# A recommender tower on one core: G's products in one row of sixteen, with x's turning and the lookups at other places

## The chip, the cores and the metric

The kernel runs on one core of a Trainium2 chip. The metric is the device time of one execution in microseconds (us). Before the change three runs took 365.39, 366.17 and 366.68 us, a median of 366.17.

The engines are PE (matrix products, with its weight loads PEld), ACT (ScalarE), DVE (VectorE), POOL (GpSimd) and SP (which issues DMAs). Each works through a list of its own in order; semaphores join the lists.

## The reference, cut to what matters

```
e = stack(tbl_f[ids[:, f]] for f in range(39))            # 512 examples x 39 fields x 16
x1 = einsum('bid,bjd,ijh->bhd', e, e,  W0)                # 128 rows for each example
x2 = einsum('bid,bjd,ijh->bhd', e, x1, W1)
z  = concat(x1.sum(-1), x2.sum(-1))                       # 512 x 256
h  = relu(concat(z, dense_ctx) @ W_top1 + b_top1)         # 512
h  = relu(h @ W_top2 + b_top2)                            # 256
y  = h @ W_top3
```

All is float32. Since x2 is only summed over d, the kernel forms G[b, i, j] = sum over d of e[b, i, d] x1[b, j, d] and then multiplies G by W1.

## The kernel before

**Tiling.** The 512 examples go in 4 chunks c of 128, a chunk in 4 blocks of 32, so there are 16 blocks k = 0 to 15. The first factor's 780 pairs of fields make 7 tiles t = 0 to 6 a block, six of 128 rows and a last one of 96 rows with the remaining 12 pairs in three copies; n = 7k + t counts the 112 tiles. A tile has 512 columns (32 examples x 16).

**A tile's way.** PE selects the two fields of each pair by a product with a 0/1 matrix (`select_pair`, L455), ACT squares the sum (`square`, L1022), ACT (t = 0, 2, 4, 6) or DVE (t = 1, 3, 5) rounds it (`round_hi`, L1027, L854), DVE forms the low rest (`take_lo`, L864), and PE adds three products of high and low parts to x1's bank (`layer1`, L479, L481, L482; only one product for t = 6). At its step n PE runs `select_pair(n)` and `layer1(n - 4)`; ACT runs `square(n)` and `round_hi(n - 1)`; DVE runs `round_hi(n - 1)` and `take_lo(n - 2)`.

**A block's way.** `turn_x(k)` (L463) brings the block's x into a layout by example, `spread_x` (L878, DVE) spreads it over a block diagonal, `xblk`. When x1's bank is whole, ACT copies it (`keep_x1h`, L1042), PE turns it (`turn_x1`, L491), ACT copies the turned form (`keep_x1`, L1048). Then `contract_d(k, pair)` (L512) forms G: for each of two pairs four products of 64 rows, each two instructions in float32, two at a time on the halves of the rows into two banks: a row of eight in the trace. ACT and DVE each copy one half of G (`keep_g`, L1052, L884). PE's step calls, with m = n - 4 and u = m mod 7: `turn_x(k)` at t = 0; `turn_x1` of the block before m's at u = 0, so t = 4; `contract_d` of the block before m's at u = 3 and u = 6, so at t = 0 and t = 3 of block k for G of block k - 2. DVE and ACT copy G at t = 1 and t = 4. DVE spreads x at t = 2. ACT copies x1 at t = 3 behind the rounding of tile 2.

**A chunk's way.** `layer2` (L542) multiplies G by W1, 39 products, spread over the tiles of blocks 4 and 5 (chunk 0), 10 and 11, 14 and 15, and the end. The perceptron (`mlp1` L553, `mlp2` L580, `mlp3` L590) of chunks 0 and 1 runs in blocks 8 and 9, 12 and 13, the others' at the end. Fields of small tables are looked up by one-hot products. For chunk 0 that is done in the head, 158 us long; for the later chunks in parts of four fields (3, 2 and 2 parts, `look_up_later`, L522), 20 products each in rows of 8, 8 and 4 at t = 6, 0 and 1, into x1's other bank; their one-hot rows are made by `later_one_hot` (L846, DVE), the results taken by `keep_looked_later` (L1150, ACT), `pick_later` (L816, DVE) and `words`. `spread_later` (L532) brings ids into place. In the last block of a chunk ACT and DVE split the next chunk's x in three parts (`split_first` L1009, `split_second` L1015, `split_rest` L768, `split_lo` L774) at t = 4, 5 and 6; then PE turns them (`turn`, L445).

**The seam.** Between blocks 3 and 4 (`seam`, L594) PE finishes block 3 and its G before chunk 1 starts: the last four tiles' `layer1`, G 2, `turn_x1(3)`, G 3 and the turning of chunk 1. `ended(k)` is true for k = 3 alone. At the end, G 15's two pairs follow each other directly, the second pair into `misc_bank` and x1's bank.

## Time and profile before

| | |
|---|---|
| runs | 365.39, 366.17, 366.68 us; median 366.17 |
| the profiled execution | 366.74 us, its span 364.9 us |
| PE busy | 228.8 us, 63% |
| DVE busy | 165.0 us, 45% |
| ACT busy | 159.1 us, 44% |
| POOL busy | 97.9 us, 27% |

The profile is one execution, and times in it count from its first instruction. "Busy" is the union of an engine's instructions; PE's and the weight loads' overlap. In a timeline a row stands for one instruction or for several alike in a row (x8), with what ended the idle time before it in brackets. PE's products overlap: the time that one takes from PE is the distance to the start of the next. DVE's and ACT's rows overlap by 0.05 to 0.15 us as well. The page's view by slices shows the first 40% of the span with PE nearly idle and the rest with PE busy in 8 or 9 tenths of most slices.

### The profile page before, as it was taken

How to read it: one execution, taken by the hardware profiler on the slowest of the kernel's cores; microseconds unless marked ns; L12 is line 12 of the kernel's file. 1: busy time of each engine (PE TensorE's matmuls, PEld its weight loads, DVE VectorE, ACT ScalarE, POOL GpSimd, SP SyncE). 2: the span in 40 equal slices, each digit the busy share in tenths (PEclk: the TensorE clock that was granted, in tenths of full speed). 3: DMA queues.
4: the chain of work that ended last, by engine and by line, in shares of the span. 5: the costliest groups of instructions: out<-in, count | busy, mean ns of one | idle time of the engine just before them, and what ended most of it. 6: DMA issues, size and time to landing. Idle time of an engine off the chain costs nothing.

```text
span 364.9 us, 4707 instructions
## 1 busy us (share of the span) xinstructions
PE 228.8 (63%) x1673; PEld 175.6 (48%) x1673; DVE 165.0 (45%) x333; ACT 159.1 (44%) x307; POOL 97.9 (27%) x107
## 2 busy tenths in 40 slices
PE   4310001000100001889998999989999999999997
PEld 4200000000000000746675887668688877788896
DVE  4350000000000010589897867989784867745411
ACT  4600000000000030488887756986855877766411
POOL 5777777777777730000000000000000000000000
PEclk9555555555555555699999999999999999999999
DMA  6810000000001000009110000000000000000000
GB/s 176 251 14 7 7 8 7 6 6 7 6 6 7 7 4 0 0 15 299 45 41 2 1 2 1 2 0 3 1 2 2 0 3 0 3 0 2 0 2 0
DMA packets 7834, 8.61 MB, mean 24 GB/s; under 512 B 2759, under 2 KB 5420, under 8 KB 7812
## 3 DMA queue, kind: packets, MB, share of 16 engines
q1 hardware_dynamic: 4516, 7.48, 7.2%
q0 software_dynamic: 3296, 0.85, 2.7%
q8 instruction: 13, 0.21, 0.3%
q14 instruction: 9, 0.07, 0.1%
HBM read 8.32 MB, written 0.00 MB: 23 GB/s over the span
## 4 chain that ended last, share of the span: by engine, by line
PE 50%; issue 34%; ACT 6%; DVE 6%; another core or an unknown queue 3%; DMA 1%; ACTq 0%; DVEq 0%
PE turn_bank L542 10%; PE g_bank L512 5%; PE pair_bank L455 5%; PE x_bank L479 5%; PE x_bank L482 4%; PE x_bank L481 4%; DVE onehot L791 2%; PE x_bank L522 2%; ACT prod_hi L1027 2%; PE turn_bank L580 2%; PE g_bank L706 2%; PE x_bank L491 2%; DVE prod_lo L864 1%; PE turn_bank L553 1%
## 5 line engine op out<-in xcount | busy, mean ns | idle before, releaser
L430 POOL DMA_INDIRECT emb<-tbl,ids_sb x103 | 97.7, 948 | 33.5 <-issue 31.1
L1022 ACT ACTIVATE prod<-pair_bank 128x512 f32<-128x512 f32 (+1 forms) x112 | 66.1, 600 | 43.0 <-PE pair_bank L455 38.1
L864 DVE TENSOR_TENSOR prod_lo<-prod,prod_hi 128x512 fp32r<-128x512 f32 x96 | 65.2, 687 | 2.6
L479 PE MATMUL x_bank<-prod_hi,pair_w_hi 128*128 128x512 f32 (+1 forms) x112 | 63.3, 565 | 2.1 <-DVE prod_lo L864 1.9
L1142 ACT ACTIVATE looked<-pair_bank 128x192 f32<-128x192 f32 x2 | 0.6, 328 | 114.3 <-remote 114.3
L808 DVE COPY_PREDICATED looked<-odd,pair_bank 128x192 f32<-128x192 int32 x2 | 0.6, 370 | 103.3 <-issue 103.3
L455 PE MATMUL pair_bank<-x,sel 117*128 117x512 bf16 (+1 forms) x112 | 42.7, 383 | 0.9 <-ACT x L1004 0.7
L542 PE MATMUL turn_bank<-g_sb,w_sb 128*128 128x128 f32 x312 | 42.3, 278 | 0.0
L542 PEld LDWEIGHTS turn_bank<-g_sb,w_sb 128*128 128x128 f32 x312 | 39.4, 191 | 3.0 <-issue 1.2
L1027 ACT ACTIVATE prod_hi<-prod 128x512 fp32r<-128x512 f32 x64 | 40.0, 625 | 0.1
L482 PE MATMUL x_bank<-prod_hi,pair_w_lo 128*128 128x512 f32 x96 | 38.1, 397 | 0.0
L481 PE MATMUL x_bank<-prod_lo,pair_w_hi 128*128 128x512 f32 x96 | 37.9, 395 | 0.0
L706 PE MATMUL g_bank<-tab_parts,onehot 125*128 125x96 bf16 x36 | 6.8, 256 | 49.2 <-issue 49.2
L706 PE MATMUL turn_bank<-tab_parts,onehot 125*128 125x96 bf16 x20 | 4.7, 237 | 47.0 <-issue 47.0
L854 DVE CAST prod_hi<-prod 128x512 fp32r<-128x512 f32 x48 | 20.4, 425 | 19.4 <-ACT prod L1022 18.8
L706 PEld LDWEIGHTS g_bank<-tab_parts,onehot 125*128 125x128 bf16 x36 | 3.6, 122 | 51.8 <-issue 51.8
L706 PEld LDWEIGHTS turn_bank<-tab_parts,onehot 125*128 125x128 bf16 x20 | 2.1, 105 | 49.7 <-issue 49.7
L512 PE MATMUL g_bank<-xblk,x_t 64*128 64x160 f32 x248 | 25.2, 322 | 0.7 <-ACT x_t L1048 0.7
L479 PEld LDWEIGHTS x_bank<-prod_hi,pair_w_hi 128*128 128x128 f32 (+1 forms) x112 | 21.7, 193 | 6.3 <-DVE prod_lo L864 3.3
L706 PE MATMUL pair_bank<-tab_parts,onehot 125*128 125x96 bf16 x40 | 5.6, 265 | 28.7 <-issue 27.6
L512 PEld LDWEIGHTS g_bank<-xblk,x_t 64*128 64x128 f32 x248 | 17.8, 186 | 7.1 <-issue 5.6
L482 PEld LDWEIGHTS x_bank<-prod_hi,pair_w_lo 128*128 128x128 f32 x96 | 18.0, 188 | 4.3
(143 smaller groups left out, 326.7 us busy)
## 6 DMA issues: line engine op xcount, KB each, us to landing
emb<-tbl,ids_sb POOLq DMA_INDIRECT x103
tab<-small SPq DMA_DIRECT2D x2, 560.0 KB
wt<-w_top SPq DMA_DIRECT2D x2, 512.0 KB, 4.5
tab<-small SPq DMA_DIRECT2D x1, 504.0 KB
wa<-pair_w_a SPq DMA_DIRECT2D x1, 448.0 KB
wb<-pair_w_b SPq DMA_DIRECT2D x1, 448.0 KB
wtd<-w_dense SPq DMA_DIRECT2D x1, 256.0 KB
dense_sb<-dense_t SPq DMA_DIRECT2D x1, 256.0 KB
```

The source lines that it names most:

```text
L430: pool.indirect_dma_start(out=emb[:, at:at + D], out_offset=None, in_=tables[f], in_offset=bass.IndirectOffsetOnAxis(ap=ids_sb[:, c * M + ...
L455: pe.matmul(pair_bank[n % 2][0:ROWS[t], :], sel[:, t, 0:ROWS[t]], block_rows(k), start=True, stop=True).then_inc(pair_sel, 1)
L479: mm = pe.matmul(x1_banks[k % 2][:, :], pair_w_hi[p, t, :], hi(n), start=(t == 0), stop=(t == FULL))
L481: pe.matmul(x1_banks[k % 2][:, :], pair_w_hi[p, t, :], lo(n), start=False, stop=False)
L482: mm = pe.matmul(x1_banks[k % 2][:, :], pair_w_lo[p, t, :], hi(n), start=False, stop=False)
L512: mm = pe.matmul(g_out(k, pair, half)[:, at * QC:(at + 1) * QC], x1_t[rows, g * H:(g + 1) * H], xblk[rows, k % XBUFS, g, :, :].rearrange(" ...
L542: mm = pe.matmul(turn_bank[:, 0:CH], w1_sb[:, i, :], g_sb[:, c % 2, i, :], start=(i == 0), stop=(i == M - 1))
L706: mm = pe.matmul(bank[:, f * 2 * E:(f + 1) * 2 * E], onehot[n][:, r, first + f, :], rows.rearrange("p r q d -> p (r q d)"), start=(r == 0 ...
L854: dve.tensor_copy(hi(n), prod[0:ROWS[t], n % RING, :]).then_inc(hi_dve, 1)
L864: dve.tensor_tensor(lo(n), prod[rows, n % RING, :], prod_hi[rows, n % RING2, :], ALU.subtract).then_inc(lo_done, 1)
L1022: act.activation(prod[0:ROWS[t], n % RING, :], pair_bank[n % 2][0:ROWS[t], :], ACT.Square).then_inc(sq_done, 1)
L1027: act.activation(hi(n), prod[0:ROWS[n % NT], n % RING, :], ACT.Copy).then_inc(hi_act, 1)
```

## The change

- G of a block (but block 3's) is formed in one row: `contract_d(k, 0)` and `contract_d(k, 1)` directly behind each other at u = 4, so t = 1. The second pair goes to `misc_bank` and x1's bank instead of G's banks. In the seam the row of G 2 stands behind tile 25's products. DVE and ACT copy both pairs at t = 2.
- `turn_x(k)` runs at t = 4 instead of t = 0 (and not in the seam), `spread_x` at t = 5 instead of t = 2.
- At t = 3 ACT copies x1 before it rounds tile 2.
- Each part's 20 lookup products run in one row at t = 4, ahead of `turn_x1`, into G's two banks (two fields each). The copy and the pick follow at t = 5 in two halves each. The one-hot rows are made at the tiles from 6 to 2 ahead of the row, those of the first part at the very start.
- The buffer of later ids holds 24 instead of 28; the last four overwrite the first when the first three parts' one-hot rows are done. The last spreading of ids moves from t = 3 of block 1 to t = 3 of block 2.

```diff
-G_AT = (3, 6)
+G_AT = 4
+G_KEPT = 2
+XT_AT = 4
+SPREAD_AT = 5
...
-LATE_AT = (NT + 1, NT + 3)
+LATE_AT = (NT + 1, 2 * NT + 3)
+IDS_HELD = 24
+LOOK_AT = 4
...
-        later_ids = sb("later_ids", [SP, SLOTS, CH], F16)
+        later_ids = sb("later_ids", [SP, IDS_HELD, CH], F16)
...
-        def later_bank(part):
-            return x1_banks[(part + 1) % 2]
+        def look_step(c, part):
+            return ((c - 1) * NB + part + (c > 1 and PARTS[c] < 3)) * NT + LOOK_AT
+        def look_at(n):
+            return [(c, part) for c in range(1, NCH) for part in range(PARTS[c]) if look_step(c, part) == n]
+        def looks_ahead_of(n):
+            return sum(look_step(c, part) < n for c in range(1, NCH) for part in range(PARTS[c]))
+        def hot_at(n):
+            return [(c, part, r) for c in range(1, NCH) for part in range(PARTS[c]) for r in range(HOT)
+                    if max(look_step(c, part) - 6 + r, (c - 1) * NB * NT) == n]
+        def later_cols(f):
+            return g_bank[f // 2][:, f % 2 * 2 * E:(f % 2 + 1) * 2 * E]
+        def later_rows(half, row):
+            return looked_rows(g_bank[half], 2, row)
...
             if k == K - 1 and pair == 1:
                 return (turned_x1(k) if half else misc_bank)[:, 0:2 * QC]
+            if pair == 1 and not ended(k):
+                return x1_banks[k % 2][:, 0:2 * QC] if half else misc_bank[:, QC:3 * QC]
             return g_bank[half][:, 0:2 * QC]
...
+                kept = 2 * (c * NB - (1 if c in SEAMS else 2))
+                if c and part == 0:
+                    pe.wait_ge(g_dve, kept)
+                if c and part == 1:
+                    pe.wait_ge(g_act, kept)
...
                 pe.wait_ge(x3_b, k // NB + 1)
+                wait(pe, g_act, 2 * (k - 1))
                 for g in range(NG):
...
                     wait(pe, x1_done, k - 1)
+                    wait(pe, g_dve, 2 * (k - 1))
                     if k == 1:
                         pe.wait_ge(dense_act, 2)
-                    c, j = divmod(k, NB)
-                    if c + 1 < NCH and 1 <= j <= PARTS[c + 1]:
-                        pe.wait_ge(picked, picks(c + 1, j - 1))
...
                 pe.wait_ge(x1_kept, k + 1)
+                if k == K - 1:
+                    pe.wait_ge(g_dve, 2 * k)
...
                 if pair == 0:
                     pe.wait_ge(x1_done, k + 1)
-                    pe.wait_ge(xblk_done, k + 1)
-                if k == K - 1 and pair == 1:
+                    pe.wait_ge(xblk_done, k + 1 if ended(k) else min(k + 2, K))
+                    pe.wait_ge(picked, len(SETS) + looks_ahead_of((k + (1 if ended(k) else 2)) * NT))
+                    wait(pe, g_act, 2 * k)
+                    wait(pe, g_dve, 2 * k)
+                elif k == K - 1:
                     pe.wait_ge(x1_done, K + 1)
-                else:
-                    wait(pe, g_act, 2 * k + pair)
-                    wait(pe, g_dve, 2 * k + pair)
+                elif ended(k):
+                    pe.wait_ge(g_act, 2 * k + 1)
+                    pe.wait_ge(g_dve, 2 * k + 1)
...
-            def look_up_later(c, part, r0, r1):
-                for r in range(r0, r1):
+            def look_up_later(c, part):
+                pe.wait_ge(picked, len(SETS) + nth(c, part))
+                pe.wait_ge(dense_dve, 2)
+                k = look_step(c, part) // NT
+                kept = 2 * k if k and ended(k - 1) else 2 * (k - 1)
+                wait(pe, g_act, kept)
+                wait(pe, g_dve, kept)
+                for r in range(HOT):
                     pe.wait_ge(later_hot_done, HOT * nth(c, part) + r + 1)
                     for f in range(LATER):
                         rows = tab_parts[part // 2][:, LATER * (part % 2) + f, 2 * r:2 * r + 2, :, :]
-                        mm = pe.matmul(later_bank(part)[:, f * 2 * E:(f + 1) * 2 * E], later_hot[:, r, f, :],
-                                       rows.rearrange("p r q d -> p (r q d)"), start=(r == 0 and f == 0),
-                                       stop=(r == HOT - 1 and f == LATER - 1))
+                        mm = pe.matmul(later_cols(f), later_hot[:, r, f, :],
+                                       rows.rearrange("p r q d -> p (r q d)"), start=(r == 0 and f % 2 == 0),
+                                       stop=(r == HOT - 1 and f % 2 == 1))
...
                 for m in range(n - LAG1, n):
                     layer1(m)
-                    if m % NT in G_AT:
-                        contract_d(k - 2, G_AT.index(m % NT))
+                    if m % NT == G_AT:
+                        contract_d(k - 2, 0)
+                        contract_d(k - 2, 1)
...
                 select_pair(n + 1)
-                turn_x(k)
                 layer2(c - 1, 0, 4)
...
-                if t == 0 and n < TILES:
+                if t == XT_AT and n < TILES:
                     turn_x(n // NT)
+                for part in look_at(n):
+                    look_up_later(*part)
                 if u == 0 and k >= 1 and not ended(k - 1):
                     turn_x1(k - 1)
-                if u in G_AT and k >= 1 and not ended(k - 1):
-                    contract_d(k - 1, G_AT.index(u))
+                if u == G_AT and k >= 1 and not ended(k - 1):
+                    contract_d(k - 1, 0)
+                    contract_d(k - 1, 1)
                 if n >= TILES:
...
                     spread_later(HEAD_SLOTS // 8 + LATE_AT.index(n), turn_bank)
-                if c + 1 < NCH:
-                    if j < PARTS[c + 1] and t == NT - 1:
-                        wait(pe, x1_done, n // NT)
-                        look_up_later(c + 1, j, 0, 2)
-                    if 1 <= j <= PARTS[c + 1] and t < 2:
-                        look_up_later(c + 1, j - 1, 2 * t + 2, min(2 * t + 4, HOT))
...
                 dve.wait_ge(looked_ok, picks(c, part))
-                f0 = LATER * part
-                dve.copy_predicated(later_looked[:, f0:f0 + LATER, :, :].rearrange("b f q d -> b f (q d)"),
-                                    odd[:, c, f0:f0 + LATER].unsqueeze(2).to_broadcast([128, LATER, E]),
-                                    looked_rows(later_bank(part), LATER, 1)).then_inc(picked, 1)
+                for half in range(2):
+                    f0 = LATER * part + 2 * half
+                    last = dve.copy_predicated(later_looked[:, f0:f0 + 2, :, :].rearrange("b f q d -> b f (q d)"),
+                                               odd[:, c, f0:f0 + 2].unsqueeze(2).to_broadcast([128, 2, E]),
+                                               later_rows(half, 1))
+                last.then_inc(picked, 1)
...
                 at = HOT * nth(c, part) + r
-                s = LATER * nth(c, part)
-                dve.wait_ge(later_ids_ok, s // 8 + 1)
+                dve.wait_ge(later_ids_ok, LATER * nth(c, part) // 8 + 1)
+                s = LATER * nth(c, part) % IDS_HELD
                 wait(dve, later_row, at + 1 - HOT)
...
-                if 1 <= j <= looks and t == 2:
-                    pick_later(c + 1, j - 1)
-                if t == 2:
-                    spread_x(k)
-                if t == 1 and k >= 2 and not ended(k - 1) and not ended(k - 2):
+                for part in look_at(n - 1):
+                    pick_later(*part)
+                if t == G_KEPT and k >= 2 and not ended(k - 1) and not ended(k - 2):
                     keep_g(k - 2, 0)
+                    keep_g(k - 2, 1)
                 if j == 0 and c >= 2 and t == 4:
                     relu1(c - 2)
-                if t == 4 and k >= 2 and not ended(k - 1) and not ended(k - 2):
-                    keep_g(k - 2, 1)
-                if j < looks and t >= 2:
-                    later_one_hot(c + 1, j, t - 2)
-                if looks and j == looks and t == 3:
+                if t == SPREAD_AT:
+                    spread_x(k)
+                for part in hot_at(n):
+                    later_one_hot(*part)
+                if look_at(n - 2) and look_at(n - 2)[0][1] == looks - 1:
                     words(0, c + 1)
...
             keep_g(K - 2, 0)
+            keep_g(K - 2, 1)
             relu1(NCH - 2)
-            keep_g(K - 2, 1)
...
                 act.wait_ge(later_spread, q + 1)
                 s0, s1 = 8 * q, min(8 * q + 8, SLOTS)
+                if s1 > IDS_HELD:
+                    act.wait_ge(later_hot_done, HOT * PARTS[1])
+                    s0, s1 = s0 - IDS_HELD, s1 - IDS_HELD
                 act.activation(later_ids[:, s0:s1, :].rearrange("p w b -> p (w b)"), halved(bank)[:, 0:(s1 - s0) * CH],
                                ACT.Copy).then_inc(later_ids_ok, 1)
...
-                if t == 2 and 1 <= j <= looks:
-                    keep_looked_later(c + 1, j - 1)
-                tile(n)
+                for part in look_at(n - 1):
+                    keep_looked_later(*part)
                 if t == 3 and k >= 1 and not ended(k - 1):
+                    square(n)
                     keep_x1h(k - 1)
-                if t == 1 and k >= 2 and not ended(k - 1) and not ended(k - 2):
+                    round_hi(n - 1)
+                else:
+                    tile(n)
+                if t == G_KEPT and k >= 2 and not ended(k - 1) and not ended(k - 2):
                     keep_g(k - 2, 0)
-                if t == 4 and k >= 2 and not ended(k - 1) and not ended(k - 2):
                     keep_g(k - 2, 1)
                 if t == 5 and k >= 1 and not ended(k - 1):
...
                     if c + 1 in SEAMS:
                         round_hi(n)
                         keep_g(k - 1, 0)
+                        keep_g(k - 1, 1)
                         keep_x1h(k)
-                        keep_g(k - 1, 1)
                         keep_x1(k)
...
```

## Rows read from the trace of the kernel before

**Rows 1.** Windows of blocks 2, 6, 7: stretch, length, busy of PE, PEld, DVE, ACT.

```profile
174.61:183.98 9.37, 9.29 (x75) 6.55 (x73) 7.88 (x19) 7.67 (x17) 0.00 (x0) 1.00 0.19 58
...
222.56:231.35 8.79, 8.79 (x67) 6.20 (x64) 7.05 (x16) 7.02 (x15) 0.00 (x0) 1.00 0.01 2
231.35:244.56 13.21, 11.82 (x76) 8.14 (x76) 11.64 (x23) 12.04 (x24) 0.00 (x0) 1.00 0.00 0
```

**Rows 2.** Timeline of PE, block 7: start, us, engine, line, operation.

```profile
233.23 0.39 PE L455 MATMUL pair_bank<-x,sel 117*128 117x512 bf16 x1
...
235.14 0.58 PE L479 MATMUL x_bank<-prod_hi,pair_w_hi 96*128 96x512 f32 x1
235.65 0.81 PE L512 MATMUL g_bank<-xblk,x_t 64*128 64x160 f32 x8
236.40 0.39 PE L455 MATMUL pair_bank<-x,sel 117*128 117x512 bf16 x1
...
237.34 0.60 PE L491 MATMUL x_bank<-idf,x1h 128*128 128x128 f32 x4
```

**Rows 3.** Timeline of PE, start of block 12.

```profile
294.56 0.38 PE L455 MATMUL pair_bank<-x,sel 117*128 117x512 bf16 x1
...
295.74 0.58 PE L479 MATMUL x_bank<-prod_hi,pair_w_hi 96*128 96x512 f32 x1
296.16 0.39 PE L455 MATMUL pair_bank<-x,sel 117*128 117x512 bf16 x1
...
298.18 0.38 PE L455 MATMUL pair_bank<-x,sel 117*128 117x512 bf16 x1
...
300.25 0.65 PE L491 MATMUL x_bank<-idf,x1h 128*128 128x128 f32 x4
```

**Rows 4.** Timeline of PE, the end of block 15.

```profile
343.50 0.39 PE L479 MATMUL x_bank<-prod_hi,pair_w_hi 96*128 96x512 f32 x1
...
344.56 0.66 PE L491 MATMUL x_bank<-idf,x1h 128*128 128x128 f32 x4
...
346.94 0.81 PE L512 MATMUL g_bank<-xblk,x_t 64*128 64x160 f32 x8
347.58 0.30 PE L512 MATMUL misc_bank<-xblk,x_t 64*128 64x160 f32 x1
...
348.23 0.38 PE L590 MATMUL turn_bank<-dense_sb,wt 128*1 128x128 f32 x2
```

**Rows 5.** Waits: who waited for whom, us in total, times, longest.

```profile
PEld x_bank L522 <- ACT x_t L1048: 2.3, 5, 0.5
...
PE turn_bank L532 <- ACT later_ids L1072: 0.5, 1, 0.5
```

**Rows 6.** Timeline of PE at the seam, blocks 3 to 4.

```profile
195.22 0.50 PE L479 MATMUL x_bank<-prod_hi,pair_w_hi 128*128 128x512 f32 x1 [0.15 <-DVE prod_lo L864]
...
197.15 0.81 PE L512 MATMUL g_bank<-xblk,x_t 64*128 64x160 f32 x8
...
199.23 0.81 PE L512 MATMUL g_bank<-xblk,x_t 64*128 64x160 f32 x8 [0.69 <-ACT x_t L1048]
```

**Rows 7.** Timeline of ACT, block 7.

```profile
233.66 0.60 ACT L1022 ACTIVATE prod<-pair_bank 128x512 f32<-128x512 f32 x1 [0.66 <-PE pair_bank L455]
...
234.67 0.43 ACT L1052 ACTIVATE g_sb<-g_bank 128x320 f32<-128x320 f32 x1
...
236.03 0.62 ACT L1027 ACTIVATE prod_hi<-prod 128x512 fp32r<-128x512 f32 x1
236.54 0.59 ACT L1042 ACTIVATE x1h<-x_bank 128x512 f32<-128x512 f32 x1
```

**Rows 8.** Timeline of DVE, block 7.

```profile
235.42 0.80 DVE L878 TENSOR_TENSOR xblk<-misc_bank,own 128x624 f32<-128x624 f32 x1
...
237.07 0.69 DVE L864 TENSOR_TENSOR prod_lo<-prod,prod_hi 128x512 fp32r<-128x512 f32 x1
...
240.62 1.30 DVE L864 TENSOR_TENSOR prod_lo<-prod,prod_hi 128x512 fp32r<-128x512 f32 x2
```

More of the change, by code:

```diff
@@ L1079, in step @@
                 splits = j == 3 and c + 1 < NCH
-                looks = PARTS[c + 1] if c + 1 < NCH else 0
                 if t == 0 and j == 0 and c >= 2:
@@ L1148, in keep_looked_later @@
                 act.wait_ge(split_done, pieces(c - 1))
-                f0 = LATER * part
-                act.activation(later_looked[:, f0:f0 + LATER, :, :].rearrange("b f q d -> b f (q d)"),
-                               looked_rows(later_bank(part), LATER, 0), ACT.Copy).then_inc(looked_ok, 1)
+                for half in range(2):
+                    f0 = LATER * part + 2 * half
+                    last = act.activation(later_looked[:, f0:f0 + 2, :, :].rearrange("b f q d -> b f (q d)"),
+                                          later_rows(half, 0), ACT.Copy)
+                last.then_inc(looked_ok, 1)
             for q in range(HEAD_SLOTS // 8):
@@ L1179, in _ @@
             keep_g(K - 2, 0)
+            keep_g(K - 2, 1)
             keep_x1h(K - 1)
-            keep_g(K - 2, 1)
             keep_x1(K - 1)
```

## The prediction

> **What bounds the kernel now.** I read the page first: PE is the busiest engine, and its busy time lies almost wholly in the last 60% of the span. The first 158 us are gathers and lookups that no edit touches. I then cut the rest into the 16 blocks (32 examples, seven tiles each) with the view of windows. The reader is to see that PE is busy 8.79 of 8.79 us in block 6 and 9.29 of 9.37 in block 2, but 11.82 of 13.21 in block 7 [rows 1]. So a block takes as long as its PE work, except where a chunk ends (blocks 3, 7, 11). There ScalarE (ACT) and VectorE (DVE) split the next chunk's x, and PE waits for them: in block 7 DVE works 11.64 us, ACT 12.04. PE work that is saved counts in full in the other blocks; in these three the order of work on ACT and DVE counts.
>
> **Part 1: one row of sixteen instead of two of eight.** In the timeline of PE, a row of eight starts 0.51 us after the product of tile 6 (235.14 to 235.65) and takes 0.75 to the next selection [rows 2]; without a row that selection starts 0.42 after the product (295.74 to 296.16) [rows 3]. So entering costs 0.09. The last block already has its sixteen in one row: 346.94 to 347.58 for the first eight, 347.58 to 348.23 for the others, 1.29 together [rows 4]. Two rows now cost 2 x (0.09 + 0.75) = 1.68, one costs 0.09 + 1.29 = 1.38: 0.30 saved, I take 0.29. Fourteen blocks' G is merged (0 to 2 and 4 to 14; 3 stays split in the seam, 15 is one row already). The bounds of a row are 0 (a new pair of banks costs a new start) and 0.38 (0.09 more where layer 2 follows).
>
> The Trainium skill, "TensorE: Matmul & The Clock Gate", section "LDWEIGHTS (loading the stationary operand)", gives columns / 1.2 GHz for a weight load whatever its rows: 107 ns for 128 columns. One bare load at entry and one at exit would be an estimated 0.21 a row instead of 0.29; the seven rows that count in full would give 1.5 instead of 2.0. Where they differ the measured row decides.
>
> PE is the bound, and nothing moves into the gap, for G 0, 4, 7, 8, 11, 12 and 13 (done in blocks 2, 6, 9, 10, 13, 14, 15): 7 x 0.29 = 2.03. The other seven rows stand in places with a price of their own (parts 3 to 5).
>
> **Part 2: the lookups.** All 140 products stay; seven rows of twenty replace 21 short ones. What goes is their wait for x1's second copy at tile 6: five waits of the weight load, 2.3 us in all [rows 5], of which about half lies beside the product before. I take 1.0 (0 to 2.3). The second spreading of ids waits 0.5 us for ACT [rows 5]; put nine tiles later, it finds its ids there: 0.5. In exchange four one-hot rows stand ahead of DVE's first rounding, in a head where PE waits for DVE. I take a loss of 0.4 (0 to 1.1). The new lookups write G's banks, whose copies are issued two tiles before; that tile's PE work is their cover, and without it they would wait for one copy, 0.5. Parts 1 and 2: 2.03 + 1.0 + 0.5 - 0.4 = 3.13 gained.
>
> **Part 3: the seam (block 3 to 4).** Now G 2's first eight stand ahead of tile 25, where PE waits for a low part anyway, and the second eight (197.15) lie beside x1's copy [rows 6]. After the change all sixteen stand between tiles 25 and 26. Tile 25 still starts when DVE gives its low part (195.22). From there it is 1.93 us to x1's copy at 197.15, now with 1.38 more in it, and then 2.08 to G 3 at 199.23 through ACT's two copies and the turning, a chain that stays. DVE is lighter in block 3, since the last pick and words go to block 2; I give 0.2 back. The loss is 1.2 (-0.3 to 1.4).
>
> **Part 4: block 7.** Counted from its first selection, at 231.35. PE reaches tile 2's selection after two tiles of 0.94 (236.40 to 237.34 [rows 2]) and 1.38 for G: 3.25. A square starts 0.43 after its selection (233.23 [rows 2], 233.66 [rows 7]), here at 3.7. Behind it stand on ACT both copies of G (0.43 long [rows 7]), tile 3's square and, new, x1's copy, and only then tile 2's rounding. With starts 0.5 apart for squares and the x1 copy (236.03 to 236.54) and 0.3 for the copies of G, it starts at 5.75, where it is now at 4.68 (236.03). It takes 0.62, so DVE's low part of tile 2 can start at 6.4 instead of 5.72 (237.07) [rows 8]. What is queued behind that instruction on DVE: the two splits, the rounding and the low parts of tiles 3 to 5, and now also the spreading over the diagonal (0.80), which was done before it. One copy of G (0.43 on ACT; I take 0.5 on DVE) went ahead instead. Tile 4's low part, now at 240.62, comes 0.7 + 0.8 - 0.5 = 1.0 later, and the turning that opens chunk 2 with it: a loss of 1.0 (0 to 1.3). G 5's saving drowns in it. Block 11 has the same order under longer PE work: 0.15 lost (-0.3 to 0.6).
>
> **Part 5: blocks 8 and 12, and the tail.** In block 12 x1's turning starts 5.69 us after the first selection (294.56 to 300.25) [rows 3]. After the change the product of tile 6 loses what stood ahead of it and hid its wait for DVE. It starts between 0.25 (two selections) and 1.18 (now, 295.74); I take 0.6. Then 0.42 to the row, 1.38 - 0.09 for it, and 2.02 for the perceptron's first layer (296.16 to 298.18) bring tile 3's selection to 4.4. Selection to square 0.43, square 0.5, x1's copy 0.6: 6.0, and PE has too little other work by then. So 0.3 is lost in each, 0.6 in both (-0.6 to 0.8), with the rows of G 6 and G 10 in it. In the tail G 14's second eight now cover x1's copy: the turning starts 1.06 after the last product (343.50 to 344.56) [rows 4]. Moved ahead, they make that product 0.54 later, and the turning then needs only 0.84 behind it (0.43 and half a copy): 0.3 lost (-0.3 to 0.4).
>
> **Part 6: what costs nothing.** x's turning for the diagonal moves along PE's own line, four short products. The new waits at tile 4 are for copies of G; by the count of part 4 they end about 0.3 us before PE comes, and without that cover the four blocks with neither layer 2 nor a perceptron would lose up to 0.3 each. x1's copy ahead of the rounding is 0.5 earlier, which makes up for the row that no longer stands before the turning.
>
> **The sum.** Gains 3.13; losses 1.2 + 1.0 + 0.15 + 0.6 + 0.3 = 3.25: 0.1 lost, which is nothing. The profiled execution took 366.74 (a span of 364.9 and 1.84 around it), 0.57 above the median of 366.17. The change leaves 366.8 by that execution and, less 0.57, 366.2 by the median.
>
> **Rivals.** (A) Faster: the losses outside the seam don't arrive, because DVE and ACT take the new places in idle time. For it: block 6 leaves DVE 1.74 us free [rows 1]. Against it: in block 7 DVE has hardly a gap before its splits. Gains 3.13 and five more rows, 1.45, less 1.2: 3.4, so 362.8. Half of that way: 364.5. (B) Slower: DVE's wait behind tile 2's late rounding bites in the lookup blocks 2, 6 and 9 too. It decides once DVE's free time there is under 1.0 us. Block 2 has 9.37 - 7.88 = 1.5 [rows 1] and gets 0.5 shorter on PE, which leaves 1.0. For it: a pick and the words come on top. Against it: counted as in part 4, tile 4's low part is there just as PE asks. At block 7's price 3 x 1.0: 369.2; at half, 367.7. (C) The merge doesn't do what it says, because a wait or a change of banks inside the row eats the saving: 2.03 goes, 368.2. The last block's row speaks against it.
>
> **How the numbers follow.** No change, 366.2 (own range 365.1 to 367.3): 0.40. A in full 0.16, half of it 0.20. B 0.17, C 0.07. What a measurement of this kernel can tell from no change is 0.3%, 1.1 us. Faster is A, 0.36; slower is B and C, 0.24. The range goes from A's full time, 363.0, to 368.0, between B's two prices.
>
> **What would show it.** In the trace after: rows of sixteen in 1.29 us with 0.09 ahead (part 1); no lookup that waits for x1's copy (2); G 3 in the seam 1 us later after block 3's first selection than now (3); in block 7 the low part of tile 2 at 6.4 and of tile 4 at 10.3 (4); x1's turning in blocks 8 and 12 at 6.0 after the first selection (5). The prediction is wrong if DVE takes its later work in blocks 3 and 7 in idle time, or if block 2, 6 or 9 gets longer.

## The result, and the profile after

The changed kernel took 366.62 us (median of 37 runs, 365.51 to 370.85), the kernel before 366.04 (37 runs, 364.89 to 366.88). The runs taken together give 1.0038 of before, with a 95% interval of 1.0021 to 1.0055; the two medians alone lie only 0.16% apart. That is slower by 0.38%, a little over the 0.3% named as what can be told from no change. The median hides two groups. 23 runs lie at 365.5 to 367.0, one at 367.5, thirteen at 368.3 to 370.9; none of the 37 runs of before is above 366.9. The thirteen have a lower mean clock on TensorE (PE): 0.991 where others have 1.0, or 0.792 to 0.800 where most others have 0.803 to 0.808. So the change does two things: it leaves the sum of the work where it was, and in a third of the executions something more costs 3 us. The profiled execution, 368.84 (span 367.0), is one of these.

The mean clock has two scales because the record of the head (the first 158 us) differs. In some runs it shows 0.50 there, in others 1.00, as in this profile. But the lower level was there too. Under a recorded 1.00 throughout, fourteen products at the end of the head take 2.89 us (149.71 to 152.60) and the next fourteen of the same form 1.63 (to 154.23):

```profile
149.71 3.06 PE L754 MATMUL x_bank<-wa,touch 128*39 128x128 f32 x14
152.60 1.70 PE L754 MATMUL x_bank<-wb,touch 128*39 128x128 f32 x14
154.23 0.59 PE L599 MATMUL g_bank<-dense_sb,wtd 128*128 128x384 f32 x1
```

So a mean of 1.0, 0.995 or 0.991 counts falls of the clock behind the head alone. A mean of 0.802 to 0.804 doesn't tell: it can stand for a fall, or for a head that was longer at the lower level (the profile of before has 0.804 without a fall, a profile below 0.804 with one).

Windows of the changed kernel: blocks 2, 6 and 7 from first selection to first selection, as in [rows 1], and two stretches of 3.5 us, one in the seam and one that begins in block 7 and ends in block 8; after POOL stand the granted clock (1.00 is 2.4 GHz), the DMA share and GB/s.

```profile
173.16:182.31 9.15, 9.15 (x75) 6.66 (x74) 8.79 (x22) 8.09 (x19) 0.00 (x0) 1.00 0.42 126
193.40:196.90 3.50, 3.50 (x19) 2.75 (x19) 1.68 (x3) 0.83 (x2) 0.00 (x0) 0.51 0.00 0
223.22:232.06 8.84, 8.84 (x72) 6.36 (x72) 7.54 (x18) 7.28 (x17) 0.00 (x0) 1.00 0.01 2
232.06:247.39 15.33, 13.17 (x77) 8.94 (x76) 12.77 (x25) 11.96 (x24) 0.00 (x0) 0.91 0.00 0
244.60:248.10 3.50, 3.50 (x22) 2.61 (x20) 1.68 (x3) 1.14 (x4) 0.00 (x0) 0.51 0.00 0
```

Blocks 2 and 6 are again PE's alone. Block 7 grew from 13.21 to 15.33 us, and in the 3.5 us around its end the clock was at 0.51, close to the 1.2 GHz level; so it was in 3.5 us of the seam. I call such a stretch a fall. Before had 1.00 in both places, in block 7 [rows 1] and in block 3 with the seam:

```profile
183.98:201.81 17.83, 16.46 (x129) 11.64 (x126) 14.82 (x30) 13.98 (x28) 0.00 (x0) 1.00 0.00 1
```

PE in block 7, as [rows 2]: the last product ahead of G's row, the row, the selection of tile 2, x1's turning.

```profile
233.69 0.40 PE L513 MATMUL x_bank<-prod_hi,pair_w_lo 128*128 128x512 f32 x1
234.02 0.81 PE L548 MATMUL g_bank<-xblk,x_t 64*128 64x160 f32 x8
...
235.31 0.39 PE L487 MATMUL pair_bank<-x,sel 117*128 117x512 bf16 x1
...
238.02 0.66 PE L524 MATMUL x_bank<-idf,x1h 128*128 128x128 f32 x4
```

The row of sixteen lasts from 234.02 to 235.31, 1.29 us, and starts 0.33 after the product ahead. Without a row the next instruction starts 0.24 after such a product: 0.09 for entering, as predicted.

The seam, as [rows 6]; in brackets the idle time and what ended it.

```profile
193.36 0.75 PE L510 MATMUL x_bank<-prod_hi,pair_w_hi 128*128 128x512 f32 x1 [1.61 <-DVE prod_lo L905]
...
194.89 1.44 PE L548 MATMUL g_bank<-xblk,x_t 64*128 64x160 f32 x8
...
197.12 0.50 PE L510 MATMUL x_bank<-prod_hi,pair_w_hi 128*128 128x512 f32 x1
...
199.01 0.66 PE L524 MATMUL x_bank<-idf,x1h 128*128 128x128 f32 x4 [0.69 <-ACT x1h L1082]
200.35 0.81 PE L548 MATMUL g_bank<-xblk,x_t 64*128 64x160 f32 x8 [0.69 <-ACT x_t L1088]
```

Tile 25's product waits 1.61 us where it waited 0.15 [rows 6], since no part of G's row stands ahead of it. The row then runs mostly at 1.2 GHz: 194.89 to 197.12, 2.23 us for 1.29 at full clock. G 3 comes at 200.35.

ScalarE (ACT) in block 7, as [rows 7], then VectorE (DVE), as [rows 8]:

```profile
235.73 0.60 ACT L1062 ACTIVATE prod<-pair_bank 128x512 f32<-128x512 f32 x1 [1.03 <-PE pair_bank L487]
...
237.34 0.63 ACT L1082 ACTIVATE x1h<-x_bank 128x512 f32<-128x512 f32 x1
237.82 0.66 ACT L1067 ACTIVATE prod_hi<-prod 128x512 fp32r<-128x512 f32 x1
```

```profile
238.51 0.69 DVE L905 TENSOR_TENSOR prod_lo<-prod,prod_hi 128x512 fp32r<-128x512 f32 x1 [0.57 <-ACT prod_hi L1067]
...
240.32 0.80 DVE L919 TENSOR_TENSOR xblk<-misc_bank,own 128x624 f32<-128x624 f32 x1
...
242.32 1.29 DVE L905 TENSOR_TENSOR prod_lo<-prod,prod_hi 128x512 fp32r<-128x512 f32 x2
```

x1's copy (237.34) now stands ahead of tile 2's rounding (237.82). DVE waits 0.57 for the rounding, takes tile 2's low part at 238.51, the spreading (L919) at 240.32, and tile 4's low part at 242.32. PE at the end of block 7:

```profile
243.06 0.50 PE L510 MATMUL x_bank<-prod_hi,pair_w_hi 128*128 128x512 f32 x1 [1.63 <-DVE prod_lo L905]
...
244.44 0.58 PE L477 MATMUL x_bank<-idb,parts 128*117 128x128 bf16 x5 [0.42 <-ACT parts L1055]
```

Before, the waits in front of these two instructions were 0.91 and 0.48 us; now they are 1.63 and 0.42. The same place before:

```profile
241.38 0.50 PE L479 MATMUL x_bank<-prod_hi,pair_w_hi 128*128 128x512 f32 x1 [0.91 <-DVE prod_lo L864]
...
242.82 0.46 PE L445 MATMUL x_bank<-idb,parts 128*117 128x128 bf16 x5 [0.48 <-ACT parts L1015]
```

The start of block 12, as [rows 3], and the tail, as [rows 4]:

```profile
296.72 0.59 PE L487 MATMUL pair_bank<-x,sel 117*128 117x512 bf16 x2
...
302.64 0.66 PE L524 MATMUL x_bank<-idf,x1h 128*128 128x128 f32 x4
```

```profile
345.74 0.40 PE L510 MATMUL x_bank<-prod_hi,pair_w_hi 96*128 96x512 f32 x1
346.61 0.71 PE L524 MATMUL x_bank<-idf,x1h 128*128 128x128 f32 x4 [0.47 <-ACT x1h L1082]
```

### The profile page after: what moved, and what is told of

It is laid out like the page before. It is cut to its first block, busy times and chain, and to the rows that moved or that the text cites. A ratio compares the mean times of both kernels' runs of the same rounds, so it can differ in the third digit from the quotient of the medians.

```text
span 367.0 us, 4717 instructions
## 1 busy us (share of the span) xinstructions
PE 230.5 (63%) x1673; PEld 177.4 (48%) x1673; DVE 164.7 (45%) x340; ACT 159.3 (43%) x314; POOL 98.7 (27%) x107
## 4 chain that ended last, share of the span: by engine, by line
PE 55%; issue 36%; DVE 6%; ACT 2%; DMA 1%; DVEq 0%; ACTq 0%
PE turn_bank L585 9%; PE x_bank L510 6%; PE pair_bank L487 6%; PE x_bank L513 5%; PE x_bank L512 5%; PE g_bank L548 3%; PE misc_bank L548 2%; PE x_bank L524 2%; PE g_bank L745 2%; PE turn_bank L623 2%; PE g_bank L565 2%; PE turn_bank L596 2%; DVE prod_lo L905 1%; PE pair_bank L745 1%; PE turn_bank L745 1%
## 5 line engine op out<-in xcount | busy, mean ns | idle before, releaser
L905 DVE TENSOR_TENSOR prod_lo<-prod,prod_hi 128x512 fp32r<-128x512 f32 x96 | 64.4, 688 | 8.8 <-ACT prod_hi L1067 7.6
L512 PEld LDWEIGHTS x_bank<-prod_lo,pair_w_hi 128*128 128x128 f32 x96 | 18.6, 194 | 2.3
```

Source lines behind the costliest of these rows:

```text
L512: pe.matmul(x1_banks[k % 2][:, :], pair_w_hi[p, t, :], lo(n), start=False, stop=False)
L905: dve.tensor_tensor(lo(n), prod[rows, n % RING, :], prod_hi[rows, n % RING2, :], ALU.subtract).then_inc(lo_done, 1)
```

## The experiments

Two theories stood against each other. The waits: the new order on ACT and DVE, and the place of the seam's row, lengthen PE's waits in blocks 3 and 7, and a wait of 1.6 us brings the clock down. Or: the cost lies in the row, the banks or the lookups, and the clock falls by itself. First, the changed kernel with one thing undone each, or with the waits filled.

**The seam's row split again.**

```diff
-                    if m % NT == G_AT:
-                        contract_d(k - 2, 0)
-                        contract_d(k - 2, 1)
+                    if m % NT == 3:
+                        contract_d(k - 2, 0)
+                    if m % NT == 6:
+                        contract_d(k - 2, 1)
...
                         keep_g(k - 1, 0)
-                        keep_g(k - 1, 1)
                         keep_x1h(k)
+                        keep_g(k - 1, 1)
```

> Only the seam's row of G 2 goes back to two rows of eight (after tiles 24 and 27), with ScalarE's order there as before; all else is the changed kernel. Theory (the waits at the end of a chunk pull the granted clock down): the first row of eight fills 0.7 us of TensorE's 1.61 us wait for tile 25's low part, so the clock stays full in the seam (193.4 to 196.9), and G 3's row starts 1.2 us sooner after block 3's first selection; the wait of 1.63 us in block 7 and a fall of the clock there remain in part of the executions. Lower group of runs 365.0 (366.2 less 1.2), upper group 366.5 to 367.5. Rival 1 (the seam's place costs nothing, the time lies in the lookup blocks or in the merged rows): lower group 366.2, as the changed kernel. Rival 2 (the clock falls by itself, whatever waits): the upper group stays near 369 and as frequent as in the changed kernel (13 of 37).

Measured: 365.07 (364.06 to 366.31, 12 runs), 0.9977 of before (0.9964 to 0.9991). PE in the seam:

```profile
191.49 0.81 PE L548 MATMUL g_bank<-xblk,x_t 64*128 64x160 f32 x8
193.07 0.51 PE L510 MATMUL x_bank<-prod_hi,pair_w_hi 128*128 128x512 f32 x1 [0.76 <-DVE prod_lo L906]
...
197.01 0.54 PE L548 MATMUL g_bank<-xblk,x_t 64*128 64x160 f32 x4 [0.69 <-ACT x_t L1089]
```

The first eight products (191.49) fill half of the wait, and 0.76 is left. The clock stays at 1.00 in the seam and falls in block 7, behind a wait of 1.64 us. Windows of the seam and of the fall:

```profile
193.00:198.00 5.00, 4.24 (x31) 3.05 (x32) 3.05 (x8) 3.16 (x8) 0.00 (x0) 1.00 0.00 0
240.20:243.50 3.30, 3.18 (x21) 2.39 (x20) 1.53 (x5) 1.90 (x4) 0.00 (x0) 0.50 0.00 0
```

The mean clock shows the fall in three more runs (0.995), and one at 0.799 most likely has it too; for the others the mean doesn't tell. No second group stands apart, and no run reaches the 366.5 expected for one. The time is where the theory had its lower group, with falls in it, so the split is worth more than the 1.2 us expected: block 3 with the seam went from 18.90 (at full clock, third experiment) to 17.43.

**Tile 2 rounded first in a chunk's last block.**

```diff
                     square(n)
+                    if j == 3:
+                        round_hi(n - 1)
                     keep_x1h(k - 1)
-                    round_hi(n - 1)
+                    if j < 3:
+                        round_hi(n - 1)
```

> Only in the last block of a chunk (blocks 3, 7, 11) ScalarE rounds tile 2 ahead of x1's copy again; all else is the changed kernel. Theory: the low part of tile 2 starts 0.5 us earlier, the wait for tile 4's low part shrinks from 1.61 and 1.63 us to about 1.1 us in blocks 3 and 7, and the granted clock doesn't fall in either (before's wait of 0.91 us had no fall): no run above 367.6, lower group 365.2 to 365.7 (366.2 less 0.5 in block 7, and less up to 0.5 in the seam). Rival 1 (this order is not what delays block 7): waits and times as in the changed kernel, 366.2 and 369. Rival 2 (the clock falls by itself): the waits shrink, the lower group is 365.5, and a third of the runs still lies 2 us and more above it.

Measured: 364.75 (363.91 to 365.62, 12 runs), 0.9969 (0.9956 to 0.9983). PE in block 7:

```profile
237.13 0.66 PE L524 MATMUL x_bank<-idf,x1h 128*128 128x128 f32 x4 [0.63 <-ACT x1h L1082]
...
241.24 0.50 PE L510 MATMUL x_bank<-prod_hi,pair_w_hi 128*128 128x512 f32 x1 [0.90 <-DVE prod_lo L905]
```

The wait is 0.90, as before the change. The profile shows no fall, nor do the two runs with a mean of 1.0, and no run lies above 365.62. The median is 0.45 under the lowest time expected; block 11 gained 0.45 too, which I hadn't counted. The price stands in the first row: x1's turning now waits 0.63 for x1's copy, in a place where PE would have waited later anyway.

**The two waits filled**, with the low parts as late as in the changed kernel.

```diff
+FILL = 6
...
+            def fill(times, kept, looks):
+                pe.wait_ge(picked, len(SETS) + looks)
+                pe.wait_ge(g_act, kept)
+                pe.wait_ge(g_dve, kept)
+                for _ in range(times):
+                    pe.matmul(g_bank[0][:, :], sel[:, 0, :], block_rows(0),
+                              start=True, stop=True)
...
+                    if m == n - 3:
+                        fill(FILL, 2 * (k - 2), looks_ahead_of(n))
                     layer1(m)
...
                     layer1(m)
+                    if n == 8 * NT:
+                        fill(FILL, 2 * 6, looks_ahead_of(n))
                     layer1(m + 1)
```

> The changed kernel with six products of 512 columns, whose result nothing reads, put on TensorE ahead of tile 4's products in blocks 3 and 7 (1.3 us of work in waits of 1.61 and 1.63 us); nothing else changes, and no low part comes earlier or later. Theory (these waits pull the clock down, the fall makes the upper group): the granted clock stays full from the head's end to the tail, all runs lie in one group at 366.0 to 366.8, none above 367.6. Rival 2 (the clock falls by itself, or for what comes later, such as the transposes at the turn): a third of the runs still near 369. Rival 3 (the upper group is not the clock but late low parts): the fillers change nothing, a third near 369 with the clock full.

Measured: 365.79 (364.99 to 366.72, 12 runs), 0.9994 (0.9980 to 1.0007). The fillers in block 7, and windows of the seam and of block 7:

```profile
239.07 1.47 PE L523 MATMUL g_bank<-x,sel 117*128 117x512 bf16 x6
240.90 0.50 PE L511 MATMUL x_bank<-prod_hi,pair_w_hi 128*128 128x512 f32 x1 [0.36 <-DVE prod_lo L919]
```

```profile
193.00:198.00 5.00, 3.78 (x27) 2.45 (x26) 2.59 (x6) 2.17 (x6) 0.00 (x0) 1.00 0.01 3
229.85:244.03 14.18, 13.27 (x82) 8.49 (x82) 12.30 (x25) 12.00 (x24) 0.00 (x0) 1.00 0.00 0
```

The clock is 1.00 in both places. Nothing came earlier, only the idle time was filled, and the upper group is gone: no run lies above 366.72, and more than half lie below the 366.0 expected. This run also gives the change's order at full clock, which the next section uses.

**Each wait by itself**: the fillers in the seam alone, then in block 7 alone.

> The changed kernel with the six idle products only in the seam's wait of 1.61 us; the wait of 1.63 us in block 7 stays open. Theory 1 (each long wait can bring the granted clock down by itself): no fall in the seam, a fall in block 7 in some executions: a lower group near 365.8, the time with fillers in both waits, and an upper group 1.1 to 1.4 us above it. Theory 2 (a fall in block 7 needs the one in the seam before it, since the changed kernel's runs show both or none): no fall at all, all runs near 365.8.

> The changed kernel with the six idle products only in block 7's wait of 1.63 us; the wait of 1.61 us in the seam stays open. Theory 1: a fall in the seam in some executions, none in block 7: a lower group near 365.8 and an upper one 1.6 us above it. Theory 2 (the two falls come together): the same here, since the seam's comes first; what would speak against both is no fall in any run, or one in block 7 in spite of the fillers.

Measured: 366.01 (365.43 to 367.73) and 365.99 (365.05 to 368.13), 12 runs each. With the seam filled, three runs lie at 367.7, 1.0 us above the next, with a mean clock of 0.799; the profiled one (365.70) is not among them and shows no fall. With block 7 filled, four lie at 367.0 to 368.1, and the profiled one (367.09) shows the fall in the seam, in this window, and none in block 7 (14.04 us):

```profile
193.00:194.90 1.90, 1.90 (x7) 1.16 (x9) 1.04 (x2) 0.25 (x1) 0.00 (x0) 0.50 0.00 0
```

So the seam's wait can bring a fall without the other one, and the first experiment's profile shows the same for block 7: theory 1. It happened in at least three and four of 12 runs. Why the changed kernel's upper group mostly has both (3 us) stays open.

**A long wait put into the kernel before.**

```diff
+TWICE = 53
...
                 rows = slice(0, 128) if t < FULL else slice(32, 64)
+                if n == TWICE:
+                    dve.tensor_tensor(lo(n), prod[rows, n % RING, :], prod_hi[rows, n % RING2, :],
+                                      ALU.subtract).then_inc(lo_first, 1)
+                    dve.wait_ge(lo_first, 1)
```

> The kernel before with one edit: VectorE takes tile 4's low part in block 7 twice (0.69 us and a semaphore), so that TensorE's wait for it grows from 0.91 us to about 1.6 us, as long as in the changed kernel; nothing of the change is in it. Theory (a wait of this length at this place pulls the clock down): block 7 is 0.7 us longer, and the granted clock falls to half there in part or all of the executions, which costs 1.4 us more: 366.7 without and 368.1 with the fall. Rival 2 (the fall belongs to something else in the changed kernel): 366.7 in all runs, clock full.

Measured: 367.36 (366.95 to 368.07, 5 runs), 1.0036 (1.0023 to 1.0049). PE at the end of block 7, and windows up to the fall and in it, of the run at 368.07:

```profile
241.25 0.50 PE L481 MATMUL x_bank<-prod_hi,pair_w_hi 128*128 128x512 f32 x1 [1.60 <-DVE prod_lo L870]
...
242.68 0.46 PE L447 MATMUL x_bank<-idb,parts 128*117 128x128 bf16 x5 [0.46 <-ACT parts L1021]
```

```profile
231.00:243.40 12.40, 10.33 (x68) 7.06 (x67) 10.96 (x21) 10.76 (x22) 0.00 (x0) 1.00 0.00 0
243.40:247.00 3.60, 3.60 (x23) 2.54 (x20) 1.45 (x3) 1.41 (x2) 0.00 (x0) 0.53 0.00 0
```

The wait is 1.60 and the clock goes to 0.53, in a kernel that has nothing of the change. One other run shows no fall (mean 1.00, 366.95); that is 1.1 above before's median, more than the 0.7 put in. For the remaining three the mean clock doesn't tell, so the fall is certain in one run of five.

**Both edits together**, run twice.

> The two edits of the first two runs together: G 2's row split again in the seam, and tile 2's rounding ahead of x1's copy in blocks 3, 7 and 11. Theory: the gains add, 1.2 and 0.5 to 1.0: 364.0 to 364.6 in all runs, no fall of the clock after the head; 0.4 to 0.55 per cent faster than the kernel before. Rival 1 (the two edits are not where the loss lies): 366.2. Rival 2: lower group 364.5, upper group near 367.

> The kernel with both edits once more, as the base of the two runs that follow and for more runs than the six it had: 362.2 to 363.9 in all runs, median 363.0, no fall of the clock after the head (theory: no wait of TensorE at a chunk's end is longer than 0.9 us). If the granted clock can also fall by itself, some runs lie 1.4 us or more above that.

Measured: 363.00 (362.21 to 363.89, 6 runs) and 363.63 (363.04 to 364.06, 5 runs); 0.9928 (0.9910 to 0.9946) and 0.9935 (0.9922 to 0.9948) of before. No run stands apart, and neither profile shows a fall. Windows of block 3 with the seam, and of block 7:

```profile
182.44:199.84 17.40, 15.86 (x113) 11.09 (x113) 14.30 (x28) 14.25 (x28) 0.00 (x0) 1.00 0.10 31
228.97:242.71 13.74, 11.77 (x77) 8.07 (x76) 12.35 (x25) 12.04 (x24) 0.00 (x0) 1.00 0.00 0
```

This beats both kernels by more than expected, since the split row takes 1.1 to 1.5 us off the seam, the rounding 0.5 more there (18.90 to 18.41 in the second experiment), and block 11 gives 0.45 (16.07 to 15.62). The three next runs build on it.

**The rows cut in two again.**

```diff
+                if u == G_AT and k >= 1 and not ended(k - 1):
+                    contract_d(k - 1, 0)
                 if m >= 0 and (not late or t >= LAG1):
                     layer1(m)
...
-                    contract_d(k - 1, 0)
                     contract_d(k - 1, 1)
```

> On the kernel with both edits: in the steps outside the seam G's row of sixteen is cut in two again, four pairs of products ahead of a tile's layer 1 and four behind it, in the same step and into the same banks; nothing else moves. Theory (each entry into and exit from such a row has its price, 0.29 us a row): seven rows count in full, 2.0 us more, 365.0. Rival C of the prediction (merging saves nothing): 363.0. By the lowest bound of 0.09 us a row: 363.6.

Measured: 368.37 (367.46 to 368.47, 5 runs), 4.7 more than its base. PE in block 14:

```profile
314.57 0.38 PE L487 MATMUL pair_bank<-x,sel 117*128 117x512 bf16 x1
314.88 0.81 PE L548 MATMUL g_bank<-xblk,x_t 64*128 64x160 f32 x8
315.63 0.50 PE L510 MATMUL x_bank<-prod_hi,pair_w_hi 128*128 128x512 f32 x1
...
316.20 0.40 PE L513 MATMUL x_bank<-prod_hi,pair_w_lo 128*128 128x512 f32 x1
316.52 0.40 PE L548 MATMUL misc_bank<-xblk,x_t 64*128 64x160 f32 x1
...
317.27 0.94 PE L585 MATMUL turn_bank<-g_sb,w_sb 128*128 128x128 f32 x6
```

Each half starts 0.31 or 0.32 after the instruction ahead (314.57 to 314.88, 316.20 to 316.52) and takes 0.75 (314.88 to 315.63, 316.52 to 317.27). Ten blocks (2, 3, 6, 7, 9, 10, 11, 13, 14, 15) and the tail are 0.3 to 0.4 us longer each. So the price of a cut here is 0.4, not 0.29, and it counts in blocks 3, 7 and 11 and in the tail as well. By the medians the loss is over twice the 2.0 expected.

**Rounding first in every block.**

```diff
                     square(n)
-                    if j == 3:
-                        round_hi(n - 1)
-                    keep_x1h(k - 1)
-                    if j < 3:
-                        round_hi(n - 1)
+                    round_hi(n - 1)
+                    keep_x1h(k - 1)
```

> On the kernel with both edits: tile 2's rounding goes ahead of x1's copy in every block, not only in the last of a chunk. Theory: in blocks 3 and 7, where that order already stands, TensorE waits 0.63 us for x1's copy ahead of x1's turning (0.12 us with the copy ahead); in the blocks without lookups in which TensorE is the bound (8, 12, 13, 14, 15) this wait now counts, 0.5 us each: 2.0 to 2.5 us more, 365.0 to 365.5. In the blocks with lookups, which lie between, nothing. Rival (the order of copy and rounding is worth nothing outside the chunk's last block): 363.0.

Measured: 364.83 (363.62 to 365.19, 6 runs), 1.2 more than its base. Blocks 8 and 12 are 0.37 longer each and block 13 0.18; blocks 14 and 15 didn't change. So x1's copy ahead of the rounding is worth about 0.9 us outside the chunk's last block, less than half of what I expected.

**The spreading at tile 3 in a chunk's last block.**

```diff
-                if t == XT_AT and n < TILES:
+                if t == (3 if j == 3 else XT_AT) and n < TILES:
...
-                if t == SPREAD_AT:
+                if t == (3 if j == 3 else SPREAD_AT):
...
-                    keep_g(k - 2, 0)
-                    keep_g(k - 2, 1)
+                    for pair in (1, 0) if j == 3 else (0, 1):
+                        keep_g(k - 2, pair)
```

> On the kernel with both edits: in the last block of each chunk x is turned and its spreading done at tile 3 instead of tiles 4 and 5, with ScalarE's copy out of the bank that x's turning shares put first; elsewhere nothing moves. Theory (the prediction's step for block 7: the spreading at tile 5 stands in VectorE's full stretch and costs 0.5 us, at tile 3 it falls into VectorE's 0.35 us of idle time): tile 4's low part in blocks 3 and 7 starts 0.4 to 0.5 us sooner, block 7 takes 13.1 to 13.2 us instead of 13.6, TensorE's wait of 0.90 us shrinks to about 0.4 us: 362.7 to 363.1 against 363.4 of the kernel with both edits. Rival (what is left in block 7 is ScalarE's work, not the spreading): block 7 stays at 13.6 us, 363.4.

Measured: 363.24 (362.73 to 363.88, 5 runs), 0.9925 (0.9911 to 0.9939): no different from its base, and not down to the 363.1 that the theory had as its upper end. PE at the end of block 7:

```profile
238.91 0.50 PE L510 MATMUL x_bank<-prod_hi,pair_w_hi 128*128 128x512 f32 x1 [0.38 <-DVE prod_lo L906]
...
240.50 0.46 PE L477 MATMUL x_bank<-idb,parts 128*117 128x128 bf16 x5 [0.63 <-ACT parts L1056]
```

Tile 4's wait shrank to 0.38 as expected, but the turning now waits 0.63 for ACT's parts instead of 0.43: block 7 went from 13.60 to 13.26 only. ACT is next behind DVE there. The seam didn't move.

## Why the prediction was right, and where not

A block is counted from its first square to the next block's, at full clock: before against the kernel with the two waits filled (us). Block 15 ends here with its own last square, and the tail goes from there to the end of the span.

| block | 0 | 1 | 2 | 3, seam | 4 | 5 | 6 | 7 | 8 |
|---|---|---|---|---|---|---|---|---|---|
| before | 7.21 | 9.34 | 9.36 | 17.83 | 9.32 | 11.44 | 8.90 | 13.09 | 10.47 |
| filled | 7.36 | 8.51 | 9.17 | 18.90 | 9.09 | 11.22 | 8.94 | 14.06 | 10.19 |

| block | 9 | 10 | 11 | 12 | 13 | 14 | 15 | tail |
|---|---|---|---|---|---|---|---|---|
| before | 9.86 | 13.65 | 16.00 | 9.82 | 8.90 | 12.99 | 11.51 | 26.75 |
| filled | 9.55 | 13.46 | 16.07 | 10.19 | 8.72 | 12.64 | 11.16 | 27.18 |

From block 0's first square to the end of the span it is 206.45 against 206.39: the forecast's balance (3.13 gained, 3.25 lost) came out at zero, as it said, and 366.2 is where the lower group lies.

- Part 1, the row: 1.29 with 0.09 ahead, as said. The term of 0.29 a row was too small where nothing else moved: 0.35 in blocks 14 and 15, 0.40 by the cut. But the seven blocks that were to gain 2.03 by it gained 1.53: blocks 6 and 10 took on lookups (part 2), and blocks 2 and 13 gave only 0.19 and 0.18, for which no run shows the reason. By the estimated 0.21 a row that I worked out from the Trainium skill, "TensorE: Matmul & The Clock Gate", section "LDWEIGHTS (loading the stationary operand)", it would have been further off.
- Part 2: no lookup waits for x1's copy any more. Block 1 is 0.83 shorter, block 0 0.15 longer; I didn't price the one-hot rows alone by a run. What I left out: the lookups also change blocks. Blocks 4 and 8 lose eight products, blocks 6 and 10 gain eight (in block 6, 12 products took 0.53, 20 take 0.85), so block 6 shows nothing of its row. Blocks 0, 1, 4, 5 and 8 together are 1.41 shorter where the prediction had 1.1 for the lookups and the ids; that makes up for most of what the rows fell short.
- Part 3: G 3 in the seam starts 16.44 after block 3's first selection (181.71 to 198.15 in the filled kernel), before 15.25: 1.19 later, said 1.2, and in the way said: tile 25 starts 0.2 sooner (11.04 after the first selection, before 11.24), and what follows takes 1.39 more. The stretch is 1.07 longer.
- Part 4: low parts of tile 2 and 4 at 6.45 and 10.26 after the first selection (said 6.4 and 10.3); block 7 is 0.97 longer (said 1.0), block 11 0.07 (0.15). The share of x1's copy is 0.46 (the second experiment), that of the spreading 0.34 (the spreading at tile 3); the remaining 0.17 wasn't tested by itself.
- Part 5: x1's turning 5.92 after block 12's first selection (296.72 to 302.64), said 6.0; block 12 is 0.37 longer (0.3). Block 8 is shorter by its lost lookups, which the sum of 0.6 for both didn't have. The tail loses 0.43 (0.3): x1's turning waits 0.47 for the copy that G 14's second eight covered.
- The rivals: A and B fell, since blocks 3 and 7 lost what was said and block 9 got no longer (block 6 by 0.04). C fell by the row. The range's lower end, called A's full time, stands at 363.0 where A's own sum gave 362.8; nothing hangs on it.

What failed is what is missing: I priced longer waits of PE by their length alone. The granted clock of [rows 1], 1.00 in each block, I took for given. In the changed kernel the fall costs 1.6 us in the seam (20.49 against 18.90) and 1.4 in block 7 (15.48 against 14.06), of which block 8 gives 0.2 back (9.96 against 10.19). Falls put thirteen of 37 runs above the range's end of 368.0. That the median is within 0.5 us of the forecast is luck in this respect: it holds because fewer than half of the runs lie in the upper group.

## What to carry to other kernels

Where PE waits anyway, a longer wait isn't free: price the clock after it, and look at the spread of the runs, not at their median alone. A row of products that is merged takes its work out of a wait that it filled; check each place where a merged row stood, and leave it split where it covers something. Before an order is changed everywhere, ask in which stage the engine behind it is full: the same move gained 0.9 us elsewhere and lost 0.5 in each chunk's last one.

## What the runs showed of the hardware

PE's clock fell from 2.4 to 1.2 GHz behind a wait of 1.60 to 1.64 us, in stretches where PE was busy for most of the time (10.33 of the 12.40 us up to the fall in the kernel before with a long wait). After waits of 0.9 us (the kernel before, the second experiment, both edits) no profile shows it. A fall cost 1.6 us in the seam; in block 7, with block 8 counted in, it cost 1.2 in the changed kernel and 0.9 in the first experiment. It did not always come at once. In the seam it began about 0.1 us behind the start of the product that ended the wait (193.44 after 193.36; 192.92 after 192.81), in block 7 later (240.18 after 239.73; 244.64 after 243.06; 243.40 after 241.25). The Trainium skill, "TensorE: Matmul & The Clock Gate", section "What's actually happening" of its part on the clock gate, says that the clock follows how busy the array has lately been; that idle products alone kept it up here agrees with this. Why the same wait brings a fall in some executions only, the runs don't show.
